# Two mixture-of-experts tile loops: the high and low parts of the down weights side by side, met by one product of 512 columns

## The chip, the cores and the metric

The program runs on one core of one Trainium2 chip. Its engines are TensorE (PE in the rows; PEld is its weight load, PEldq and PEq what its sequencer does by itself), VectorE (DVE), ScalarE (ACT), GpSimd (POOL) and SyncE (SP); each has an instruction stream of its own, and they meet at semaphores. The metric is the device time of one execution in microseconds, lower is better.

## The reference

Four layers, each with a normalised input and a normalised output that is added to a residual of 4 x 512 tokens by 256 features, in float32:

```
x = x + LN(scan(LN(x)))                 # state-space scan, 16 states
x = x + LN(moe_silu(LN(x)))             # 16 experts, 2 of them per token, H = 176, one shared expert
x = x + LN(attention(LN(x)))            # 32 heads of 8, 8 key heads
x = x + LN(moe_gelu(LN(x)))             # 16 experts, 2 per token, F = 128, two shared experts, with biases
```

Only the two expert layers are touched. For a token and each of its two experts, the silu layer computes `silu(x @ w1[e]) @ w2[e]`, and the gelu layer `(gelu(x @ g[e] + gb[e]) * (x @ w1[e] + b1[e])) @ w2[e] + b2[e]`. The results are weighted and added to those of the shared experts.

## The kernel before, in words

Both expert layers are built by one function, `sparse_moe`. After the gate, the sorting and the shared experts, it runs a loop over 47 tiles of 128 rows, the **tile loop**. A tile holds rows of tokens that all go to one expert, so the loop is unrolled over tiles, and the expert's weights are addressed by a register.

Products are made in float32r, a format that keeps the high part of a float32. Each factor is split into a high and a low part, and a product is the sum of three: high by high, low by high, high by low. For a tile g the work is, with the line numbers of the profile:

- GpSimd gathers the 128 rows by an indirect DMA into XG (L1044).
- TensorE turns them (`turn_x`, L893), ScalarE copies the high part (L1010), VectorE subtracts to get the low part (`x_low`, L1205).
- TensorE makes the up product of six matmuls (`up`, L906), in the gelu layer after one for the bias (L902).
- ScalarE applies silu (L1021), or gelu (L1017), in which case VectorE multiplies (`gated`, L1212).
- TensorE turns the result (`turn_h`, L916), ScalarE copies the high part (L1027), VectorE makes the low one (`h_low`, L1216).
- TensorE makes the down product (`down`, L930). In the silu layer the 176 hidden features are two halves of 88 (`nh` is 2), so that it has six matmuls of 256 columns: HTH by WDH, HTL by WDH, HTH by WDL, each for both halves. In the gelu layer `nh` is 1, and it has one matmul for the bias (L925) and three of 256 columns.
- VectorE copies the 256 columns of PSUM to TY (`y_copy`, L1223), and SyncE stores them (L1057).

Each engine walks the tiles in an order written out by hand, on TensorE (L942 is the load of the expert number):

```
for g in range(-2, NTILE + 1):
    if g + 2 < NTILE:
        expert[g + 2] = eng.value_load(eid[0:1, g + 2:g + 3], min_val=0, max_val=NE - 1)
        turn_x(g + 2)
    if 0 <= g + 1 < NTILE:
        up(g + 1, expert[g + 1])
    if 0 <= g < NTILE:
        turn_h(g)
    if 0 <= g - 1 < NTILE:
        down(g - 1, expert.pop(g - 1))
```

`value_load` reads one integer from SBUF into a register of TensorE's sequencer (TENSOR_LOAD in the rows), computes a range test (FUSED_REGOPS) and asserts it (SEQ_ASSERT). The sequencer also works out the address of each weight matrix (FUSED_REGOPS and ALU_OP at L906 and L930) and passes the semaphore waits. VectorE's order in a step is `x_low(g + 2)`, `gated(g + 1)` in the gelu layer, `h_low(g)`, `y_copy(g - 1)`. A down product alternates between the PSUM banks 7 and 4, TY has four buffers, XG four.

The high down weights lay in a place of their own (`w2_hi`, allocated with the layer; `w_down_hi` at 99872), the low ones elsewhere (`w2_lo` at 192000, `w_down_lo` at 192032).

Of the kernel before, what the change touches and what calls it, by code (L numbers as in the profile page):

```python
# [18 lines left out]
F32, F32R, BF16, U32 = mybir.dt.float32, mybir.dt.float32r, mybir.dt.bfloat16, mybir.dt.uint32  # L19
I32 = mybir.dt.int32  # L20
ACT, ALU, AX = mybir.ActivationFunctionType, mybir.AluOpType, mybir.AxisListType

P = 128
NB, L, D = 4, 512, 256
T = NB * L
NT, TB = T // P, L // P
KD = D // P
DR, NS = 128, 16
NE = 16
H0 = 176  # L30
J0 = -(-(NE + 1) * H0 // P)
SH = 2
E1 = NE + SH
# [5 lines left out]
SLOT = 32  # L39
NTILE = (2 * T - NE) // P + NE  # L40
# [29 lines left out]
def program(nc, a, out, ctx):  # L70
    def sb(stack, name, shape, dt=F32):
        return stack.enter_context(nc.sbuf_tensor(name, shape, dt))
# [10 lines left out]
    PS = ctx.enter_context(nc.psum_tensor("PS", [P, 8, BANK], F32))  # L83
# [33 lines left out]
    dve, act, pe, pool = nc.vector, nc.scalar, nc.tensor, nc.gpsimd  # L117
# [179 lines left out]
    def over(name, shape, dt, base, skip=0):  # L297

        return nc.alloc_sbuf_tensor_at(name, shape, dt, offset=base + skip)
# [32 lines left out]
    HALF = H0 // 2  # L332
    W2_AT = 192000
    W2L = over("w2_lo", [HALF, 2 * (NE + 1), D], F32R, W2_AT)
# [3 lines left out]
    with ExitStack() as s:  # L338
# [89 lines left out]
        with ExitStack() as s1:  # L428
# [5 lines left out]
            e = sb(s1, "e", [P, KD, T])  # L434
# [308 lines left out]
    def sparse_moe(s, region, layer, gelu, gate, WU_, WD_, HU, rows, halves, shared_need, first_lows, last_lows, chunks, ys, xs, bias_of=None, in_x=False):  # L743

        (WUH, WUL), (WDH, WDL) = WU_, WD_
        grouped = not gelu
        with ExitStack() as s0:
# [7 lines left out]
            TY = over(f"ty_{layer}", [P, 4, D], F32, base, 8192)  # L755
            TG = over(f"tg_{layer}", [P, 2, P], F32, base, 12288)
            nh = halves
# [9 lines left out]
            HTH, HTL = (over(f"ht{x}_{layer}", [P, 2, nh, P], F32R, shared_base, at_) for x, at_ in (("h", 4096), ("l", 8192)))  # L767
            gw = sb(s0, f"gate_w_{layer}", [P, KD, NE])
# [19 lines left out]
            eid = sb(s0, f"eid_{layer}", [P, NG_], I32)  # L788
# [3 lines left out]
            NU8 = NB * 2  # L792
            if gelu:
                b1raw, b2raw, b1p, b2p, OH, ohs, sbias = bias_of

            with nc.Block() as block:

                @block.tensor
                def _(eng):
# [6 lines left out]
                    for q in range(NB):  # L806
                        tok = slice(q * L, (q + 1) * L)
                        n = 0
# [110 lines left out]
                    def down(g, e):  # L919
                        eng.wait_ge(hl_ready.handle, hl_ready.at(g + 1))  # L920
                        if g >= 2:
                            eng.wait_ge(y_out.handle, y_out.at(g - 1))
                        to = PS[:, (7, 4)[g % 2], 0:D]
                        if gelu:
                            pe.matmul(to, OH[:, g:g + 1].to_broadcast([3 * SLOT, P]), b2p[:, :], start=True, stop=False)  # L925
                        n = 0
                        for h_, w_ in ((HTH, WDH), (HTL, WDH), (HTH, WDL)):
                            for j in range(nh):
                                at_ = bass.ds(e, 1) if nh == 1 else bass.ds(e * nh + j, 1)
                                ins = pe.matmul(to, h_[0:rows, g % 2, j, :], w_[:, at_, :].rearrange("p o d -> p (o d)"),  # L930
                                                start=n == 0 and not gelu, stop=n == 3 * nh - 1)
                                n += 1
                        ins.then_inc(y_psum.handle, 1)
# [5 lines left out]
                    expert = {}  # L939
                    for g in range(-2, NTILE + 1):  # L940
                        if g + 2 < NTILE:
                            expert[g + 2] = eng.value_load(eid[0:1, g + 2:g + 3], min_val=0, max_val=NE - 1)  # L942
                            turn_x(g + 2)
                        if 0 <= g + 1 < NTILE:
                            up(g + 1, expert[g + 1])
                        if 0 <= g < NTILE:
                            turn_h(g)
                        if 0 <= g - 1 < NTILE:
                            down(g - 1, expert.pop(g - 1))

# [109 lines left out]
                def _(eng):  # L1060
# [158 lines left out]
                    def y_copy(g):  # L1219
                        eng.wait_ge(y_psum.handle, y_psum.at(g + 1))  # L1220
                        if g >= 4:
                            eng.wait_ge(stored[g % 4].handle, stored[g % 4].at(16 * (g // 4)))
                        dve.tensor_copy(TY[:, g % 4, :], PS[:, (7, 4)[g % 2], 0:D]).then_inc(y_out.handle, 1)  # L1223
# [56 lines left out]
    with ExitStack() as s:  # L1280
        _, region = sb_base(s, "region0", [P, 3584])
        W1H, W2H = sb(s, "w1_hi", [P, KD, NE + 1, H0], F32R), sb(s, "w2_hi", [HALF, 2 * (NE + 1), D], F32R)
# [36 lines left out]
        sparse_moe(s, region, "silu", False, gate, (W1H, W1L), (W2H, W2L), H0, HALF, 2, 3, (0, 5, 6, 1, 2, 3, 4), (7, 8, 9, 10), chunks, ys0, xs0, in_x=True)  # L1319
# [3 lines left out]
    G_AT = {"region": 85536, "w_down_hi": 99872, "w_up_hi": 118304, "w_up_lo": 155168, "w_down_lo": 192032, "end": 210464}  # L1323
    WUH_, WUL_ = (over(f"w_up_{x}", [P, KD, E1, 2 * P], F32R, G_AT[f"w_up_{x}"]) for x in ("hi", "lo"))
    WDH_, WDL_ = (over(f"w_down_{x}", [P, E1, D], F32R, G_AT[f"w_down_{x}"]) for x in ("hi", "lo"))
# [577 lines left out]
    with ExitStack() as s:  # L1903
        _, region = sb_base(s, "region1", [P, 3584])
        assert region == G_AT["region"]
        sb(s, "weights_gelu", [P, (G_AT["end"] - G_AT["w_down_hi"]) // 4])
# [11 lines left out]
        n_loads_of["gelu"] = 2  # L1918

# [30 lines left out]
        sparse_moe(s, region, "gelu", True, gate, (WUH_, WUL_), (WDH_, WDL_), 2 * P, P, 1, N_UP + 1, (N_UP, N_UP + 1, N_UP + 2), (), chunks2, ys, xs,  # L1950
# [46 lines left out]
```

## Time and profile before

| what | value |
|---|---|
| time, median of 3 runs | 1413.32 us (1413.03 to 1413.43) |
| the profiled execution | 1413.42 us, of which the span of the trace is 1411.6 us |
| mean granted TensorE clock over the span | 0.872 of full speed |
| PE, PEld busy | 73%, 44% of the span |
| DVE, ACT, POOL busy | 70%, 51%, 32% of the span |
| silu tile loop | from about 430 to 537 us of the span |
| gelu tile loop | from about 1256 to 1355 us of the span |

The shares are over four layers with different limits, so they say little about the tile loops; the windows of the two loops do. Busy time of TensorE counts matmuls, which are pipelined and overlap, and the work of its sequencer is not counted as busy at all: it appears only where one asks for a line.

### The profile page before, as it was taken

The page shows a single profiled execution, that of the slowest core. Times are in us where ns is not written, and L with a number is a line of the kernel's source. Part 1 is how long each engine was busy: PE and PEld are TensorE (multiplying, and loading weights), DVE is VectorE, ACT ScalarE, POOL GpSimd, SP SyncE. Part 2 cuts the span into 40 slices and gives each one's busy share as a digit, 9 for nine tenths or more (in the row PEclk, how much of TensorE's full clock was granted, in tenths as well). Part 3 has the DMA queues.
Part 4 walks back from the last instruction along what each step waited for, and adds up shares of the span by engine and source line. Part 5 has one row for each costly group of instructions (what it writes and reads, how often), then busy time and mean ns, then how long its engine had stood idle before and what let it go on. Part 6 is the DMA issues. An engine that isn't in the chain of part 4 may idle for free. (4 is left out here: it accounts for less than half of the span.)

```text
span 1411.6 us, 19886 instructions
## 1 busy us (share of the span) xinstructions
PE 1036.2 (73%) x5294; PEld 623.0 (44%) x5294; DVE 992.4 (70%) x1952; ACT 724.5 (51%) x1453; POOL 445.6 (32%) x508
## 2 busy tenths in 40 slices
PE   1828887873679991164999999999999854988830
PEld 0302222221378881062555555555555342877720
DVE  5489999997765554853787878787778347746646
ACT  2746554636533441331576767676767576334322
POOL 4046666664013435442101010101010062034444
PEclk9959999997657996565999999999999975989975
DMA  6000000003302335106000000000000021014434
GB/s 162 0 0 0 1 0 0 0 0 88 119 16 83 124 114 172 45 0 156 8 23 15 22 15 22 15 22 15 22 15 23 1 71 60 1 57 128 128 94 127
DMA packets 60514, 69.39 MB, mean 49 GB/s; under 512 B 9708, under 2 KB 50274, under 8 KB 60450
## 3 DMA queue, kind: packets, MB, share of 16 engines
q1 hardware_dynamic: 52866, 47.89, 11.8%
q0 software_dynamic: 7584, 20.72, 5.0%
q8 instruction: 32, 0.52, 0.2%
q14 instruction: 32, 0.26, 0.1%
HBM read 39.48 MB, written 20.71 MB: 43 GB/s over the span
## 5 line engine op out<-in xcount | busy, mean ns | idle before, releaser
L1783 DVE TENSOR_REDUCE mx<-PS 128x1 f32<-128x512 f32 x512 | 326.7, 685 | 114.8 <-PE PS L1661 112.2
L1760 ACT ACTIVATE probs<-PS 128x512 f32<-128x512 f32 x512 | 277.8, 603 | 131.5 <-PE PS L1670 128.1
L1670 PE MATMUL PS<-qT_max,kT 128*128 128x512 f32 x512 | 223.8, 443 | 2.9 <-ACT qT_max L1750 0.7
L1661 PE MATMUL PS<-kT,qT 128*128 128x512 f32 x512 | 197.4, 411 | 15.1 <-issue 14.8
L720 POOL TENSOR_TENSOR hC<-h,Cb 128x1024 f32<-128x1024 f32 x64 | 150.5, 2352 | 81.0 <-DVE h L700 79.3
L1670 PEld LDWEIGHTS PS<-qT_max,kT 128*128 128x128 f32 x512 | 95.9, 189 | 134.1 <-ACT probs L1760 113.2
L1681 PE MATMUL PS<-probs,v_rows 128*32 128x512 f32 x1024 | 136.4, 604 | 13.8 <-DVE o L1806 13.1
L594 PE MATMUL PS<-hC,ident 128*128 128x512 f32 x256 | 130.2, 632 | 22.0 <-POOL hC L720 21.3
L700 DVE TENSOR_TENSOR_SCAN h<-dA,PS 128x1024 f32<-128x1024 f32 x64 | 145.6, 2276 | 0.0
L185 PE MATMUL PS<-ident,YN 128*128 128x128 f32 x128 | 34.6, 448 | 134.8 <-ACT YN L255 134.8
L1661 PEld LDWEIGHTS PS<-kT,qT 128*128 128x128 f32 x512 | 98.3, 193 | 38.6 <-issue 15.2
L1400 POOL MEMSET q_rows<- 128x32 f32 x30 | 3.8, 128 | 343.5 <-PE PS L1628 343.5
L656 ACT ACTIVATE dA<-dtT,Aneg 128x511 f32<-128x511 f32 (+1 forms) x128 | 83.8, 711 | 32.7 <-DVE h L700 32.7
L689 DVE TENSOR_TENSOR PS<-PS,uT 128x1024 f32<-128x1024 f32 x64 | 78.9, 1233 | 9.7 <-PE PS L578 6.2
L185 PEld LDWEIGHTS PS<-ident,YN 128*128 128x128 f32 x128 | 18.6, 204 | 150.1 <-ACT YN L255 150.1
L594 PEld LDWEIGHTS PS<-hC,ident 128*128 128x128 f32 x256 | 45.8, 195 | 78.0 <-POOL hC L720 43.1
L1044 POOL DMA_INDIRECT xg_silu<-xs_silu,gidx_silu x47 | 44.6, 949 | 109.8 <-PE PS L893 59.8
L1044 POOL DMA_INDIRECT xg_gelu<-xs_gelu,gidx_gelu x47 | 44.5, 946 | 105.8 <-PE PS L893 56.7
L578 PE MATMUL PS<-bc_stack,sel 96*128 (+1 forms) x128 | 40.9, 403 | 38.4 <-DVEq L682 26.2
L642 ACT ACTIVATE Cb<-PS 128x512 f32<-128x512 f32 x64 | 37.7, 589 | 29.8 <-PE PS L585 29.8
L1681 PEld LDWEIGHTS PS<-probs,v_rows 128*32 128x32 f32 x1024 | 20.5, 108 | 56.6 <-ACT probs L1760 41.9
L235 ACT ACTIVATE mv<-mv 128x4 f32<-128x4 f32 x16 | 3.2, 203 | 80.9 <-DVE mv L133 80.9
(369 smaller groups left out, 2145.9 us busy)
## 6 DMA issues: line engine op xcount, KB each, us to landing
kT<-k_turned SPq DMA_DIRECT2D x128, 64.0 KB, 2.0
ys_silu<-ty_silu SPq DMA_DIRECT2D x47, 128.0 KB, 1.7
ys_gelu<-ty_gelu SPq DMA_DIRECT2D x47, 128.0 KB, 1.7
w_lo_raw<-in_L_ffn_w SPq DMA_DIRECT2D x1, 2816.0 KB
w_lo_raw<-in_L_ffn_w SPq DMA_DIRECT2D x2, 1408.0 KB, 8.7
X<-in_L_attn_x SPq DMA_DIRECT2D x4, 512.0 KB, 5.5
x_silu<-X SPq DMA_DIRECT2D x1, 2048.0 KB, 7.5
xs_silu<-YN SPq DMA_DIRECT2D x1, 2048.0 KB, 7.5
```

Of the source, the lines that this page charges most:

```text
L185: ins = pe.transpose(half_bank(t)[:, k * P:(k + 1) * P], YN[:, t, k * P:(k + 1) * P], ident[:, :])
L594: ins = pe.matmul(PY, ident[:, :], hC[:, u % 4, n, :], start=(g == 0 and n == 0), stop=(g == NPAIR - 1 and n == GN - 1))
L656: ins = act.activation(dA[:, u % 4, n, 1:L], dtT[:, k, tok1], ACT.Exp, scale=Aneg[:, k, g * GN + n:g * GN + n + 1])
L689: dve.tensor_tensor(PD[:, u % 2, :, :], PB, uT[:, u // NPAIR, tok].unsqueeze(1).to_broadcast([P, GN, L]), ALU.mult)\
L700: dve.tensor_tensor_scan(h[:, u % 2, :, :].rearrange("p n l -> p (n l)"), dA[:, u % 4, :, :].rearrange("p n l -> p (n l)"), PD[:, u % 2, : ...
L720: pool.tensor_tensor(hC[:, u % 4, :, :], h[:, u % 2, :, :], Cb[:, g, :, :], ALU.mult)\
L1044: pool.indirect_dma_start(out=XG[:, g % 4, :], out_offset=None, in_=xs[:, :], in_offset=bass.IndirectOffsetOnAxis(ap=gidx[:, g:g + 1], axi ...
L1661: pe.matmul(PS[:, (NX * p + c) % MB, :], QT[:, p, i * P:(i + 1) * P], KT[:, p, h, :], start=True, stop=True).then_inc(s_ps.handle, 1)
L1670: pe.matmul(PS[:, SB0 + (NX * p + n) % SB, :], KT[:, p, h, k * P:(k + 1) * P], QM[:, p, :], start=True, stop=True)\
L1681: ins = pe.matmul(PS[h * SLOT:(h + 1) * SLOT, 6, :], Vs[:, p, k, :], PT[:, (TB * p + k) % PB_, h, :], start=k == 0 and p == 0, stop=k == T ...
L1760: act.activation(PT[:, (TB * p + k) % PB_, h, :], PS[:, SB0 + (NX * p + n) % SB, :], ACT.Exp, scale=float(HD) ** -0.5).then_inc(p_ready.ha ...
L1783: dve.tensor_reduce(mx[:, p, c:c + 1], PS[:, (NX * p + c) % MB, :], AX.X, ALU.max).then_inc(max_done.handle, 1)
```

## The change

The high and the low down weights of a layer become two halves of one allocation, `w2_both` as [88, 2, 34, 256] and `w_down_both` as [128, 2, 18, 256], high first in the silu layer and low first in the gelu layer (HI_AT tells which half is the high one). The product HTH by high and the one HTH by low become one matmul of 512 columns, into both halves of a PSUM bank; the bias product and HTL by high are added to the high half. The silu layer's six matmuls per tile become four (512, 256, 256, 512 columns), the gelu layer's four become three (512, 256 for the bias, 256). VectorE's copy of 256 columns becomes a `tensor_reduce` that adds the two halves. The load of the expert number stands at the end of the step, for the tile that the next step begins with. The allocations move accordingly: the gelu layer's small tiles begin at 99872 now, and its copy of the gate weights is left out, as nothing used it.

```diff
-    W2L = over("w2_lo", [HALF, 2 * (NE + 1), D], F32R, W2_AT)
+    G_AT = {"region": 85536, "small": 99872, "w_up_hi": 118304, "w_up_lo": 155168, "w_down_lo": 192032, "w_down_hi": 210464, "end": 228896}
+    W2_BYTES = 2 * (NE + 1) * D * 4
+    W2_BOTH = over("w2_both", [HALF, 2, 2 * (NE + 1), D], F32R, W2_AT - W2_BYTES)
+    W2H, W2L = (W2_BOTH[:, x, :, :] for x in range(2))
...
-                        to = PS[:, (7, 4)[g % 2], 0:D]
+                        to = PS[:, (7, 4)[g % 2], :].rearrange("p (x d) -> p x d", x=2)
+
+                        def of_expert(j):
+                            return bass.ds(e, 1) if nh == 1 else bass.ds(e * nh + j, 1)
+
+                        def both(j, start, stop):
+                            return pe.matmul(to, HTH[0:rows, g % 2, j, :], WDB[:, :, of_expert(j), :].rearrange("p x o d -> p x (o d)"), start=start, stop=stop)
+
+                        both(0, True, False)
                         if gelu:
-                            pe.matmul(to, OH[:, g:g + 1].to_broadcast([3 * SLOT, P]), b2p[:, :], start=True, stop=False)
-                        n = 0
-                        for h_, w_ in ((HTH, WDH), (HTL, WDH), (HTH, WDL)):
-                            for j in range(nh):
-                                at_ = bass.ds(e, 1) if nh == 1 else bass.ds(e * nh + j, 1)
-                                ins = pe.matmul(to, h_[0:rows, g % 2, j, :], w_[:, at_, :].rearrange("p o d -> p (o d)"),
-                                                start=n == 0 and not gelu, stop=n == 3 * nh - 1)
-                                n += 1
+                            pe.matmul(to[:, HI_AT, :], OH[:, g:g + 1].to_broadcast([3 * SLOT, P]), b2p[:, :], start=False, stop=False)
+                        for j in range(nh):
+                            ins = pe.matmul(to[:, HI_AT, :], HTL[0:rows, g % 2, j, :], WDH[:, of_expert(j), :].rearrange("p o d -> p (o d)"),
+                                            start=False, stop=nh == 1)
+                        for j in range(1, nh):
+                            ins = both(j, False, j == nh - 1)
                         ins.then_inc(y_psum.handle, 1)
...
-                    expert = {}
+                    def expert_of(g):
+                        return eng.value_load(eid[0:1, g:g + 1], min_val=0, max_val=NE - 1)
+
+                    expert = {0: expert_of(0)}
                     for g in range(-2, NTILE + 1):
                         if g + 2 < NTILE:
-                            expert[g + 2] = eng.value_load(eid[0:1, g + 2:g + 3], min_val=0, max_val=NE - 1)
                             turn_x(g + 2)
...
                         if 0 <= g - 1 < NTILE:
                             down(g - 1, expert.pop(g - 1))
+                        if g + 3 < NTILE:
+                            expert[g + 3] = expert_of(g + 3)
...
-                        dve.tensor_copy(TY[:, g % 4, :], PS[:, (7, 4)[g % 2], 0:D]).then_inc(y_out.handle, 1)
+                        bank = PS[:, (7, 4)[g % 2], :]
+                        dve.tensor_reduce(TY[:, g % 4, :], bank.rearrange("p (x d) -> p d x", x=2), AX.X, ALU.add).then_inc(y_out.handle, 1)
...
-    WDH_, WDL_ = (over(f"w_down_{x}", [P, E1, D], F32R, G_AT[f"w_down_{x}"]) for x in ("hi", "lo"))
+    WD_BOTH = over("w_down_both", [P, 2, E1, D], F32R, G_AT["w_down_lo"])
+    WDL_, WDH_ = (WD_BOTH[:, x, :, :] for x in range(2))
```

## Rows read from the trace of the kernel before

**Rows 1.** The page's chain of work that ended last, by line.
```profile
PE PS L906 3%; PE PS L893 1%; PE PS L819 1%; PE PS L930 1%; POOL xnT_hi L1270 1%; PE PS L849 1%; POOL xnT_lo L1270 1%; PE PS L811 1%; PE PS L855 1%; PE PS L902 0%; PE PS L916 0%; PE PS L925 0%; DVE YN L1253 0%; DMA xnT_lo<-ys_gelu,slot_of_token 0%; DVE sl_gelu L1067 0%
```
**Rows 2.** Windows, silu then gelu loop: length, busy by engine, PEclk, DMA share, GB/s.
```profile
444.40:527.20 82.80, 79.90 (x608) 70.96 (x609) 44.69 (x116) 37.37 (x114) 34.03 (x36) 1.00 0.38 121
1266.60:1347.00 80.40, 71.16 (x547) 63.09 (x548) 48.77 (x159) 32.35 (x117) 34.96 (x37) 1.00 0.40 128
```
**Rows 3.** Timeline of weight loads, one gelu tile: start, us, engine, line, idle before.
```profile
1301.78 0.20 PEld L893 LDWEIGHTS PS<-ident,xg_gelu 128*128 128x128 f32 x2 [0.47 <-issue]
...
1303.11 0.19 PEld L930 LDWEIGHTS PS<-w_down_hi,htl_gelu 128*128 128x128 f32 x1
1303.22 0.19 PEld L930 LDWEIGHTS PS<-w_down_lo,hth_gelu 128*128 128x128 f32 x1
1303.78 0.20 PEld L893 LDWEIGHTS PS<-ident,xg_gelu 128*128 128x128 f32 x2 [0.36 <-issue]
```
**Rows 4.** Line 942 in that tile: count, ns min/median/max, first and last start.
```profile
L942 PEldq TENSOR_LOAD <-eid_gelu x1: 436/436/436, 1302.9 to 1302.9; - x1
...
L942 PEldq SEQ_ASSERT  x1: 18/18/18, 1303.6 to 1303.6; - x1
```
**Rows 5.** Line 893's loads, two per tile, in the silu and the gelu loop.
```profile
L893 PEld LDWEIGHTS PS<-ident,xg_silu x78: 137/142/146, 444.4 to 527.2; 128*128 128x128 f32 x78
...
L893 PEld LDWEIGHTS PS<-ident,xg_gelu x80: 137/141/144, 1266.6 to 1347.0; 128*128 128x128 f32 x80
```
**Rows 6.** Line 942's load of the expert number in the two loops.
```profile
L942 PEldq TENSOR_LOAD <-eid_silu x41: 296/303/343, 441.4 to 528.6; - x41
...
L942 PEldq TENSOR_LOAD <-eid_gelu x41: 297/467/551, 1265.9 to 1348.1; - x41
```
**Rows 7.** Line 930's register operations in the silu loop, 440 to 530 us.
```profile
L930 PEldq FUSED_REGOPS  x82: 60/60/60, 440.9 to 528.2; - x82
L930 PEldq ALU_OP  x82: 32/32/32, 441.2 to 528.5; - x82
```
**Rows 8.** Line 930 in 482.61 to 482.63, then in 482.72 to 482.74 us.
```profile
L930 PEldq ALU_OP  x1: 32/32/32, 482.6 to 482.6; - x1
...
L930 PEldq ALU_OP  x1: 32/32/32, 482.7 to 482.7; - x1
```
**Rows 9.** VectorE by line, the loop's copy and the kernel's largest reduction: busy, mean ns.
```profile
L1223 DVE COPY ty_gelu<-PS 128x256 f32<-128x256 f32 x47 | 19.5, 415 | 0.4 <-PE PS L930 0.4
...
L1783 DVE TENSOR_REDUCE mx<-PS 128x1 f32<-128x512 f32 x512 | 326.7, 685 | 114.8 <-PE PS L1661 112.2
```
**Rows 10.** Timeline of VectorE, one gelu tile and the beginning of the next.
```profile
1302.68 0.42 DVE L1205 TENSOR_TENSOR txl_gelu<-PS,txh_gelu 128x256 fp32r<-128x256 f32 x1 [0.57 <-ACT txh_gelu L1010]
...
1303.80 0.42 DVE L1223 COPY ty_gelu<-PS 128x256 f32<-128x256 f32 x1
1304.67 0.42 DVE L1205 TENSOR_TENSOR txl_gelu<-PS,txh_gelu 128x256 fp32r<-128x256 f32 x1 [0.45 <-ACT txh_gelu L1010]
```
**Rows 11.** Three stores' issues (timeline of SyncE), each with line 942's load after it.
```profile
1265.47 0.33 SPq L1057 DMA_DIRECT2D ys_gelu<-ty_gelu  x1
L942 PEldq TENSOR_LOAD <-eid_gelu x1: 297/297/297, 1265.9 to 1265.9; - x1
...
1300.14 0.32 SPq L1057 DMA_DIRECT2D ys_gelu<-ty_gelu  x1
L942 PEldq TENSOR_LOAD <-eid_gelu x1: 546/546/546, 1300.8 to 1300.8; - x1
...
488.43 0.32 SPq L1057 DMA_DIRECT2D ys_silu<-ty_silu  x1
L942 PEldq TENSOR_LOAD <-eid_silu x1: 335/335/335, 489.3 to 489.3; - x1
```
**Rows 12.** Window behind the second of these issues, columns as in rows 2.
```profile
1301.14:1301.34 0.20, 0.20 (x4) 0.17 (x2) 0.05 (x1) 0.20 (x2) 0.19 (x1) 1.00 0.94 333
```
**Rows 13.** The chain of waits behind the last gelu tile.
```profile
1354.20 0.44 DVE ty_gelu L1223
```

More of the change, by code:

```diff
@@ L743, in sparse_moe @@
     def sparse_moe(s, region, layer, gelu, gate, WU_, WD_, HU, rows, halves, shared_need, first_lows, last_lows, chunks, ys, xs, bias_of=None, in_x=False):
-        (WUH, WUL), (WDH, WDL) = WU_, WD_
+        (WUH, WUL), (WDH, WDL, WDB, HI_AT) = WU_, WD_
         grouped = not gelu
@@ L767, in sparse_moe @@
             HTH, HTL = (over(f"ht{x}_{layer}", [P, 2, nh, P], F32R, shared_base, at_) for x, at_ in (("h", 4096), ("l", 8192)))
-            gw = sb(s0, f"gate_w_{layer}", [P, KD, NE])
+            gw = None if gelu else sb(s0, f"gate_w_{layer}", [P, KD, NE])
             gh, gl = sb(s0, f"gate_hi_{layer}", [P, KD, NE], F32R), sb(s0, f"gate_lo_{layer}", [P, KD, NE], F32R)
@@ L792, in sparse_moe @@
             NU8 = NB * 2
+            assert nc.sbuf_base <= (G_AT["w_up_hi"] if gelu else W2_AT - W2_BYTES), nc.sbuf_base
             if gelu:
@@ L1281, in program @@
         _, region = sb_base(s, "region0", [P, 3584])
-        W1H, W2H = sb(s, "w1_hi", [P, KD, NE + 1, H0], F32R), sb(s, "w2_hi", [HALF, 2 * (NE + 1), D], F32R)
+        W1H = sb(s, "w1_hi", [P, KD, NE + 1, H0], F32R)
         W1L, W1_raw = sb_low(s, "w1_lo", [P, KD, NE + 1, H0])
@@ L1318, in program @@
         boundary("scan_to_silu", y_src, True, make_pe=make_y, split=(XH, XL), loads=loads, yq_at=region, more_act=weights_high)
-        sparse_moe(s, region, "silu", False, gate, (W1H, W1L), (W2H, W2L), H0, HALF, 2, 3, (0, 5, 6, 1, 2, 3, 4), (7, 8, 9, 10), chunks, ys0, xs0, in_x=True)
+        sparse_moe(s, region, "silu", False, gate, (W1H, W1L), (W2H, W2L, W2_BOTH, 0), H0, HALF, 2, 3, (0, 5, 6, 1, 2, 3, 4), (7, 8, 9, 10), chunks, ys0, xs0, in_x=True)
         w_early.base += 32
-    G_AT = {"region": 85536, "w_down_hi": 99872, "w_up_hi": 118304, "w_up_lo": 155168, "w_down_lo": 192032, "end": 210464}
     WUH_, WUL_ = (over(f"w_up_{x}", [P, KD, E1, 2 * P], F32R, G_AT[f"w_up_{x}"]) for x in ("hi", "lo"))
-    WDH_, WDL_ = (over(f"w_down_{x}", [P, E1, D], F32R, G_AT[f"w_down_{x}"]) for x in ("hi", "lo"))
+    WD_BOTH = over("w_down_both", [P, 2, E1, D], F32R, G_AT["w_down_lo"])
+    WDL_, WDH_ = (WD_BOTH[:, x, :, :] for x in range(2))
     WD_raw = over("w_down_lo_raw", [P, E1, D], F32, G_AT["w_down_lo"])
@@ L1905, in program @@
         assert region == G_AT["region"]
-        sb(s, "weights_gelu", [P, (G_AT["end"] - G_AT["w_down_hi"]) // 4])
         b1p, b2p = (sb(s, f"b{n}_parts", [3 * SLOT, D], BF16) for n in (1, 2))
@@ L1918, in program @@
         n_loads_of["gelu"] = 2
+        assert nc.sbuf_base <= G_AT["w_up_hi"]
         def clear(eng):
@@ L1948, in program @@
                  more_act=down_high)
-        sparse_moe(s, region, "gelu", True, gate, (WUH_, WUL_), (WDH_, WDL_), 2 * P, P, 1, N_UP + 1, (N_UP, N_UP + 1, N_UP + 2), (), chunks2, ys, xs,
+        sparse_moe(s, region, "gelu", True, gate, (WUH_, WUL_), (WDH_, WDL_, WD_BOTH, 1), 2 * P, P, 1, N_UP + 1, (N_UP, N_UP + 1, N_UP + 2), (), chunks2, ys, xs,
                    bias_of=(b1_raw, b2_raw, b1p, b2p, OH, ohs, sbias))
```

## The prediction

> **What bounds the kernel now.** I read the page's chain first, to see whether the touched lines are on it at all, then the two tile loops as windows, then one tile of TensorE, and last the sequencer's own instructions line by line. The chain [rows 1] runs through L906, L893, L930 and L916, so the tile loops lie on the path. The windows [rows 2] show TensorE busy for 79.90 of 82.80 us and 71.16 of 80.40 us at full clock, which looks like a loop bound by matmuls. One tile says otherwise [rows 3]: the last two weight loads of the down product start 0.11 us apart, so the next tile's first load could start at about 1303.33; it starts at 1303.78, and the idle time before it is put down to "issue". What fills the gap are instructions that count as busy on no engine [rows 4]: the load of the expert number starts at 1302.9 and takes 0.436 us, then come the range test, the assert at 1303.6 and a wait that is already met, 0.42 us from the load's end to 1303.78. From 1301.78 to 1302.9 the sequencer works through the addresses and waits of the tile. So 1.13 + 0.44 + 0.42 = 1.99 us is the whole tile (1301.78 to 1303.78): TensorE's sequencer is never idle, and it, not the array, sets the period. The mean period is 2.18 us in the silu loop and 2.06 us in the gelu loop (527.2 - 444.4) / 38 and (1347.0 - 1266.6) / 39 [rows 5]. What the change is worth is therefore counted in instructions of the sequencer and in the time of that load, and not in matmuls.
>
> **The matmuls.** The columns stay (1536 per silu tile, 1024 per gelu tile); two pairs of weight load and matmul go in the silu loop, one in the gelu loop. A pair of 256 columns comes every 0.11 us though its weight load takes 0.19 us [rows 3], so the load already runs beside the matmul before it, and nothing is left to save by dropping it; the array has the gap above to spare. I take nothing.
> The Trainium skill, in "TensorE: Matmul & The Clock Gate", section "The mechanism", says that a weight load overlaps matmuls in flight only when it goes to another row group. These loads all fill the same rows, so by that rule the pairs would be serial and each dropped load would return its time; the 0.11 us pitch disagrees. It is rival 5.
>
> **The expert number.** The load is moved from ahead of `turn_x(g + 2)` to behind `down(g - 1)` of the step before, for tile g + 3. Between those two places stands nothing: in both kernels TensorE's stream is down, load, turn_x, up, turn_h, down. I take 0; it passes no DMA and no wait.
>
> **The addresses.** In a silu tile the down product has four register operations: two FUSED_REGOPS for the two halves in the high weights and two ALU_OPs that add the base of the low weights to them (82 of each in 41 tiles) [rows 7]. HTH and HTL by the high weights share a register already, since there are two FUSED_REGOPS for four matmuls. With one allocation and the high half first, the address of `both(j)` is the address of half j of the high weights, so it is shared too and the two ALU_OPs go. The price of one: it takes 32 ns, but the two stand 0.11 us apart (0.09 to 0.13 by the two windows that hold them) [rows 8], and the sequencer is the bound. 2 x 0.11 = 0.22 us per tile, 41 tiles, **9.0 us**. Ends: 2.6 us by their own 32 ns, 10.7 us by 0.13. I take the pitch because a sequencer that is never idle pays it. Behind it nothing is late: the array needs 16 pairs of about 0.11 us per tile, 1.8 us, under the new 1.96. In the gelu tile there are two addresses before (high, low) and two after (both, high), with the bias product moved behind the first: 0, at most 0.02 us per tile either way, 0.8 us.
>
> **The load's own time.** Its median is 0.303 us in the silu loop and 0.467 in the gelu loop [rows 6]. The stores say why [rows 11]: issued 0.68 us after a store of TY, it took 0.546; after 0.89 us, 0.335; both ended 1.22 us after the store's issue. After 0.40 us it took 0.297. In between the store's packets fill the DMA engines (94% busy, 333 GB/s) [rows 12]. So a load that meets this burst waits for its end, and one that starts 0.4 us after the issue is through before it.
> The reduction moves the issue. It reads 512 elements per partition where the copy read 256: 0.685 instead of 0.415 us [rows 9], 0.27 us later. A gelu load at 0.68 comes to 0.41, the harmless case, and when its tile is shorter, nearer still. A silu load at 0.89 comes to 0.89 - 0.27 - 2 x 0.22 = 0.18 (the load stands two ALU_OPs earlier in its tile, and the tile before it is shorter by them): harmless too, but at 0.62 if the ALU_OPs stay. So the gelu load falls to 0.30: 0.164 us per tile by the medians, of which I take 0.15 because some loads are at 0.30 already (the least is 0.297); 41 tiles, **6.2 us**. Ends: 7.0 us from 0.467 to 0.297, and a loss of 5.5 us (rival 3).
>
> **VectorE.** The 0.27 us lies in its queue ahead of the next `x_low`, behind which nothing else waits at once. Between the copy's end (1304.22) and that `x_low` (1304.67) it has 0.45 us [rows 10], which covers 0.27 and a tile shorter by 0.15, barely. Without that cover, all 0.27 would be on the path. The bank is waited for two tiles later, TY has four buffers: no wait is added. Only after the last tile is it bare (there the copy is on the chain [rows 13]): 0.27 in each of two loops, **0.5 us** lost.
> The Trainium skill, in "VectorE: DVE Perf Modes", section "Rules for kernel authors", speaks against this edit: a reduction on the hot path runs at the plain rate and is the slowest operation of the engine. The 0.685 us agrees on the rate; by that rule a loop bound by VectorE would lose 0.27 us in each of 82 tiles, 22 us. It is rival 4.
>
> The rest (places in SBUF, start and stop flags, the dropped buffer) adds and removes no instruction.
>
> **The sum.** 9.0 + 6.2 - 0.5 = 14.7 us. The profiled execution took 1413.42 us, 1.8 more than its span and 0.1 more than the median, so 1398.7 us.
>
> **The rivals.**
> 1. Only the addresses pay, and the gelu load stays at its 0.467 because something else than the store slows it: 1413.4 - 9.0 + 0.5 = 1404.9. For it: few pairs of issue and load carry the reason. Against: both slow ones end at the same 1.22 us.
> 2. The change does not do what the shared allocation suggests: the address with two halves gets a register of its own and four operations stay in the silu tile. Then its load stands 0.62 us behind the issue, in the burst. With the end fixed at 1.22, and each longer load pushing the next one back by as much, 1.22 - 0.62 = 0.60 settles where load = 0.60 - (load - 0.303), at 0.45: 0.15 x 41 = 6.0 us lost, 6.2 gained in the gelu loop, 0.5 lost at the ends: 1413.7, no change. For it: the low weights' address is not shared now [rows 7]. Against: it is a different base now.
> 3. Slower: the load meets the burst wherever it stands within 1.22 us of the issue. The same balance in the gelu loop (distance 0.75 now, 0.32 after, counted with a load of 0.303) gives a load of 0.60, 0.135 x 41 = 5.5 us lost; in the silu loop (0.17) 0.68, 0.37 - 0.22 = 0.15 x 41 = 6.2 lost: 1413.4 + 11.7 + 0.5 = 1425.6. It decides if a load within 0.4 us of the issue is hit. Against: 0.297 at 0.40.
> 4. Slower: VectorE becomes the bound, because pairs 256 elements apart are read at half the rate: 2 x 0.54 + 0.15 = 1.22 us. From 0.42 + 0.45 = 0.87 on (0.71 with the shorter tile) it is late; 0.35 passed on whole in 82 tiles is 29 us, less 15.2 gained, plus 1.6 at the ends: 1429. For it: no row has such a stride. Against: `x_low` makes what is used a step later, so that a delay need not pass on.
> 5. The weight loads are serial after all: (2 + 1) x 0.19 x 41 = 23 us, 1390. Against: the 0.11 us pitch.
>
> **How the numbers follow.** Forecast 0.70 (1395 to 1402), rival 1 0.10, rival 2 0.08, rival 3 0.05, rival 4 0.03, rival 5 0.04. Faster 0.84, no change within 0.2% (2.8 us, what a measurement can tell) 0.08, slower 0.08. The range of 1393 to 1408 holds the forecast and rival 1 and leaves 0.2 out.
>
> **What would show it.** Right: in the silu loop no ALU_OP at the down product's line, 82 FUSED_REGOPS, and a period of 1.96; in the gelu loop the load's median at 0.30 and a period of 1.90; stores issued 0.2 to 0.4 us ahead of the load; a reduction of 0.685 us. Wrong: ALU_OPs that stay, a load over 0.4 us in either loop, idle time of TensorE put down to VectorE, or a down product whose matmuls of 512 columns come more than 0.23 us apart.

## The result, and the profile after

The changed kernel takes **1396.99 us** (median, 1396.14 to 1398.18) beside 1413.38 us (1413.03 to 1414.12) of the kernel before on the same chip: a ratio of 0.9887, with a 95% interval of 0.9874 to 0.9899, 16.4 us less. Beside other kernels on another chip the ratio was 0.9875 (0.9858 to 0.9891), below. The forecast was 1398.7 us, range 1393 to 1408. The profiled execution took 1397.1 us, its span 1395.3 us.

The first view is that of the line of `value_load` (L950 after, L942 before), first in the silu loop and then in the gelu loop, with the count, the ns (minimum, median, maximum) and the first and last start. These rows answer to [rows 6]:

```profile
L950 PEldq TENSOR_LOAD <-eid_silu x41: 295/302/311, 442.3 to 520.0; - x41
...
L950 PEldq TENSOR_LOAD <-eid_gelu x41: 296/300/312, 1255.8 to 1331.6; - x41
```

41 loads are 40 tiles, so these rows give the periods as well. Silu: (520.0 - 442.3) / 40 = 1.94 us, where the same 41 loads before gave (528.6 - 441.4) / 40 = 2.18. Gelu: 75.8 / 40 = 1.895, before 82.2 / 40 = 2.056. The gelu load fell from a median of 0.467 us to 0.300 and its maximum from 0.551 to 0.312; the silu load's maximum fell from 0.343 to 0.311. In 40 tiles that is 9.5 us and 6.4 us, 15.9 of the 16.3 by which the span became shorter: nearly the whole gain lies in the two tile loops.

The second view is that of the sequencer's register operations at the two lines of the down product in the silu loop (L933 for the wide product, L939 for the low half), which answer to [rows 7]:

```profile
L933 PEldq FUSED_REGOPS  x41: 60/60/60, 443.9 to 521.6; - x41
...
L939 PEldq FUSED_REGOPS  x42: 60/60/60, 442.1 to 521.8; - x42
```

No ALU_OP stands at either line: four register operations per silu tile became two.

The third view is the timeline of VectorE in a gelu tile (start, us, engine, line, operation, and the idle time ahead of it in brackets), which answers to [rows 10]:

```profile
1288.71 0.28 DVE L1230 TENSOR_TENSOR htl_gelu<-PS,hth_gelu 128x128 fp32r<-128x128 f32 x1
1288.91 0.68 DVE L1238 TENSOR_REDUCE ty_gelu<-PS 128x256 f32<-128x512 f32 x1
1289.68 0.42 DVE L1219 TENSOR_TENSOR txl_gelu<-PS,txh_gelu 128x256 fp32r<-128x256 f32 x1
```

The reduction takes 0.68 us, and `x_low` starts at 1289.68 with no idle time named. Of the 0.45 us that stood between the copy and `x_low` before, 1289.68 - 1288.91 - 0.68 = 0.09 is left.

The fourth view puts a store's issue (SyncE's timeline) beside the load behind it, which answers to [rows 11]:

```profile
1291.52 0.32 SPq L1071 DMA_DIRECT2D ys_gelu<-ty_gelu  x1
L950 PEldq TENSOR_LOAD <-eid_gelu x1: 300/300/300, 1291.8 to 1291.8; - x1
...
471.10 0.32 SPq L1071 DMA_DIRECT2D ys_silu<-ty_silu  x1
L950 PEldq TENSOR_LOAD <-eid_silu x1: 302/302/302, 471.4 to 471.4; - x1
```

Both loads now start about 0.3 us behind the issue (medians of the last 41: 0.24 silu, 0.32 gelu) where they started at 0.96 and 0.75 before.

The loops as windows, silu then gelu (length, busy time by engine, PEclk, DMA share, GB/s), answer to [rows 2]:

```profile
442.28:519.97 77.69, 77.69 (x567) 67.97 (x565) 55.94 (x122) 39.45 (x121) 35.89 (x38) 1.00 0.43 135
1255.77:1331.56 75.79, 73.62 (x524) 59.90 (x523) 60.51 (x162) 33.23 (x120) 35.62 (x38) 1.00 0.44 138
```

VectorE works for 60.51 of 75.79 us in the gelu loop, where it worked for 48.77 of 80.40. Read alone, this row would say that the change moved work onto an engine that has little to spare, and the row's PE that the array is full. Neither sets the period yet, as the experiments show.

### The profile page after: what moved, and what is told of

Its sections match the earlier page's. It is cut to its first block and busy times, and to the rows that moved or that the text cites. A ratio compares the mean times of both kernels' runs of the same rounds, so it can differ in the third digit from the quotient of the medians.

```text
span 1395.3 us, 19510 instructions
## 1 busy us (share of the span) xinstructions
PE 1031.3 (74%) x5153; PEld 608.2 (44%) x5153; DVE 1014.0 (73%) x1952; ACT 724.6 (52%) x1453; POOL 445.3 (32%) x508
```

## The experiments

The theory that the runs test: TensorE's sequencer sets the period of both loops, an address costs its pitch of 0.11 us, and the load is slow only where it meets the packets of the store issued ahead of it. Below, a load that a store makes longer than 0.30 us is called hit, and any other one free. The rivals: the load is slow for another reason (its place in SBUF, the gelu loop itself), the matmuls pay, or the longer reduction costs.

All times, with the mean periods over the last 41 loads of each loop (for the fourfold load over its last ten, which are 36 tiles). Each ratio is to the kernel before on the same chip (1412.3 to 1413.4 us), with its 95% interval.

| kernel | us | ratio | silu period, load (median) | gelu period, load (median) |
|---|---|---|---|---|
| before | 1413.38 | 1 | 2.18, 0.303 | 2.056, 0.467 |
| after | 1396.99 | 0.9887 (0.9874 to 0.9899) | 1.94, 0.302 | 1.895, 0.300 |
| reduction alone | 1410.52 | 0.9986 (0.9974 to 0.9997) | 2.29, 0.413 | 1.914, 0.300 |
| after, copy | 1411.05 | 0.9989 (0.9975 to 1.0003) | 2.10, 0.478 | 2.054, 0.483 |
| after, four addresses | 1412.08 | 0.9997 (0.9981 to 1.0013) | 2.285, 0.356 | 1.895, 0.300 |
| after, one address less in gelu | 1392.81 | 0.9856 (0.9833 to 0.9878) | 1.94, 0.302 | 1.792, 0.301 |
| before, load ahead of down | 1406.29 | 0.9951 (0.9931 to 0.9971) | 2.169, 0.301 | 1.915, 0.302 |
| before, store later | 1405.48 | 0.9934 (0.9912 to 0.9957) | 2.17, 0.300 | 1.914, 0.301 |
| after, copy, load ahead of down | 1398.29 | 0.9901 (0.9883 to 0.9918) | 1.941, 0.302 | 1.910, 0.301 |
| after, four addresses, load ahead of down | 1408.33 | 0.9970 (0.9959 to 0.9982) | 2.192, 0.300 | 1.911, 0.300 |
| after, again | 1395.33 | 0.9875 (0.9858 to 0.9891) | 1.94, 0.302 | 1.895, 0.300 |
| after, no range test | 1379.10 | 0.9751 (0.9717 to 0.9785) | 1.784, 0.301 | 1.635, 0.301 |
| after, one load for four tiles | 1379.00 | 0.9752 (0.9721 to 0.9783) | 1.787 | 1.634 |
| before, no range test | 1384.99 | 0.9796 (0.9765 to 0.9827) | 1.993, 0.411 | 1.623, 0.300 |

### The change taken apart

**The reduction alone**, in the kernel before:

```diff
-dve.tensor_copy(TY[:, g % 4, :], PS[:, (7, 4)[g % 2], 0:D])
+bank = PS[:, (7, 4)[g % 2], :]
+dve.tensor_reduce(TY[:, g % 4, :], bank.rearrange("p (x d) -> p d x", x=2), AX.X, ALU.add)
```

> The kernel before, with the reduction over 512 elements in place of the copy and nothing else; the second half of the bank that it adds is whatever stands there, so the sum is not the reference's. Theory (TensorE's sequencer sets the period, and the load of the expert number is slow only where it meets a store's packets): the store is issued 0.27 us later in both loops. The gelu load, at 0.75 us behind the issue before, falls from 0.467 to 0.30 (6.2 us gained); the silu load, at 0.957, comes to about 0.7, meets the packets and rises from 0.303 to about 0.43 (0.13 x 41 = 5.3 us lost); 0.5 lost at the two ends. Time within 2 us of before, 1411.5 to 1414.5, with periods of about 2.30 (silu) and 1.90 (gelu). Rival (the gelu load became faster for another reason, such as the new place of the weights): the gelu load stays at 0.467 and the silu load at 0.303, time 1413.9. Rival (the longer reduction is passed on by VectorE): 0.27 x 82 = 22 us lost, 1435.

It took 1410.52 us, 1.8 less than before, and the two loops went opposite ways, as the theory has it. The rows of `value_load`'s line:

```profile
L942 PEldq TENSOR_LOAD <-eid_silu x41: 299/413/559, 442.7 to 534.3; - x41
...
L942 PEldq TENSOR_LOAD <-eid_gelu x41: 296/300/312, 1269.8 to 1346.4; - x41
```

The gelu load fell to 0.300 with the weights and the matmuls of before, which leaves the reduction alone as its cause. The silu load rose from 0.303 to 0.413, and its period from 2.18 to 2.29. VectorE passed on nothing: 22 us were the rival's price.

**The copy in place of the reduction**, in the kernel after (the diff above, reversed):

> The kernel after, with the copy of 256 elements in place of the reduction: the two halves are not added, which leaves that part of the computation out. Theory: the two register operations of the silu tile are still gone, and its load, 0.24 us behind the issue after, comes to 0.51 and is still through (0.51 + 0.30 = 0.81) before the packets that start about 0.83 us behind an issue: silu period 1.94. The gelu load comes back to about 0.7 us behind the issue and to 0.45 us: gelu period 2.04. Sum 1397.0 + 6 = 1403 to 1405. If the silu load at 0.51 is hit already, it settles at 0.507 and 8 us more are lost: 1412. Rival (the gelu load is faster for the new place of the weights or the order of the matmuls): the gelu load stays at 0.30 and the time falls by the 0.5 us of the two ends, 1396.5. Rival (the reduction costs VectorE time on the path): faster than after by more than 1 us.

It took 1411.05 us: the first figure (1403 to 1405) was missed, and the alternative named behind it (1412) came true. The gelu load is slow again (0.483), as expected. But the silu loop, with its two addresses gone, was hit as well. Store issues and loads of five tiles, in order of time:

```profile
450.90 0.32 SPq L1071 DMA_DIRECT2D ys_silu<-ty_silu  x1
L950 PEldq TENSOR_LOAD <-eid_silu x1: 300/300/300, 451.4 to 451.4; - x1
...
454.72 0.32 SPq L1071 DMA_DIRECT2D ys_silu<-ty_silu  x1
L950 PEldq TENSOR_LOAD <-eid_silu x1: 303/303/303, 455.1 to 455.1; - x1
...
456.62 0.32 SPq L1071 DMA_DIRECT2D ys_silu<-ty_silu  x1
L950 PEldq TENSOR_LOAD <-eid_silu x1: 393/393/393, 457.2 to 457.2; - x1
...
458.53 0.32 SPq L1071 DMA_DIRECT2D ys_silu<-ty_silu  x1
L950 PEldq TENSOR_LOAD <-eid_silu x1: 527/527/527, 459.2 to 459.2; - x1
...
460.65 0.32 SPq L1071 DMA_DIRECT2D ys_silu<-ty_silu  x1
L950 PEldq TENSOR_LOAD <-eid_silu x1: 478/478/478, 461.4 to 461.4; - x1
```

From 445.6 to 455.1 the loads start 0.38 to 0.49 us behind the issue and take 0.30. At 457.2 it starts 0.58 behind and takes 0.393, at 459.2 it starts 0.70 behind and takes 0.527. A load that is hit lengthens its tile, and the longer tile moves the load further behind the issue; all 33 loads from 457.2 on take 0.37 us or more. My 0.51 + 0.30 = 0.81 left 0.02 us to the packets at 0.83, less than the tiles differ among themselves. What moved the load from 0.43 to 0.58 between two tiles is open.

So **neither half of the change is worth more than 2 us alone, and both together are worth 16**: the addresses bring the silu load to a place where it is hit unless the store goes out later, and the later store hits the silu load unless the addresses are gone.

**Four register operations in the silu tile**, in the kernel after:

```diff
-ins = pe.matmul(to[:, HI_AT, :], HTL[...], WDH[:, of_expert(j), :]...
+ins = pe.matmul(to[:, HI_AT, :], HTL[...], (WDH if gelu else WDL)[:, of_expert(j), :]...
```

> The kernel after, but in the silu loop the product of the low halves of h reads the low weights and not the high ones, so that no address is shared and four register operations stand in the tile, as before; low times low replaces low times high, which leaves that part of the computation out. Theory: two operations of 0.124 us return (0.25 x 41 = 10 us), and the load moves from 0.24 to about 0.74 us behind the store's issue, where it meets the packets and takes about 0.39 instead of 0.30 (3.7 us): 1397 + 14 = 1411, silu period 2.27, gelu unchanged. Without the meeting: 1407 with the load at 0.30. Rival (the matmuls that went pay in the silu loop, or the shared form of the product): the two operations are hidden, 1397 to 1399.

All four register operations are of one kind here:

```profile
L933 PEldq FUSED_REGOPS  x86: 42/54/65, 442.1 to 537.6; - x86
...
L939 PEldq FUSED_REGOPS  x82: 46/58/69, 444.6 to 536.0; - x82
```

The kernel took 1412.08 us, with the matmul shapes, the weights' places and the reduction of the kernel after. The silu period is that of the reduction alone (2.285 and 2.29), so the wide product gives back nothing without the addresses. The gelu loop, untouched, kept 1.895.

**One address less in the gelu tile**, the same edit with `(WDL if gelu else WDH)`:

> The kernel after, but in the gelu loop the product of the low halves of h reads the low weights, whose address the first product has computed already: one ALU_OP less per gelu tile, no matmul more or less. Low times low replaces low times high, which leaves that part of the computation out. Theory (the sequencer is the bound, an operation costs its pitch): 0.112 us x 41 = 4.6 us gained, 1392.4, gelu period 1.78. Rival (after the change the gelu loop is bound by VectorE, which works for 1.68 of 1.89 us, or by the array): the operation is hidden, 1397 (within 1 us). Rival (an operation costs its own 32 ns): 1.3 us gained, 1395.7.

In the gelu loop of the kernel after, the wide product's line (L933) and the low half's (L939) have an ALU_OP each; here only the first is left:

```profile
L939 PEldq ALU_OP  x42: 32/32/32, 1257.5 to 1334.5; - x42
...
L933 PEldq ALU_OP  x42: 32/32/32, 1258.4 to 1331.3; - x42
```

It took 1392.81 us, and the gelu period fell by 1.895 - 1.792 = 0.103 us: an operation that takes 32 ns costs 0.10. The gelu loop after the change is therefore bound neither by the array nor by VectorE.

### The place of the load, by itself

**The load ahead of the down product**, in the kernel before (same instructions, other order):

```diff
 for g in range(-2, NTILE + 1):
     ...
+        if g + 3 < NTILE:
+            expert[g + 3] = expert_of(g + 3)
         down(g - 1, expert.pop(g - 1))
```

> The kernel before, with one thing moved: the load of the expert number (with its test and its assert) stands ahead of the down product of its step and not behind it. Same instructions, same number, other order; copy and weights as before. Theory (a load is slow only from 0.55 to 0.93 us behind a store's issue, by the loads of the six traces so far): the load leaves that stretch in both loops, the gelu load falls from 0.467 (mean 0.446) to 0.30, the silu load stays at 0.30; 0.145 x 41 = 6.0 us gained, 1406 to 1407 beside 1412.3 to 1413.4, periods 2.17 (silu) and 1.91 (gelu). Rival (the slow load belongs to the gelu loop, its place in SBUF or its neighbours, and not to the store): load 0.45, time as before. Rival (the later down product delays what follows by its 0.8 us on the chain between tiles): slower than before.

**The store later**, in the kernel before (one wait more on SyncE, nothing on the other engines):

```diff
 eng.wait_ge(y_out.handle, y_out.at(g + 1))
+if g + 4 < NTILE:
+    eng.wait_ge(xl_ready.handle, xl_ready.at(g + 5))
 eng.dma_start(ys[g * P:(g + 1) * P, :], TY[:, g % 4, :])
```

> The kernel before, with one wait more on SyncE: each store of a tile's y is issued only when VectorE has finished the x_low behind the copy, 0.87 us later; nothing changes on the four other engines. Theory (the place of the load behind the store's issue decides): the gelu load comes from 0.755 to about 0 or to 1.95 us behind the nearest issue before it, the silu load from 0.957 to about 0.1; both free, the gelu load at 0.30, 6.0 us gained, less 0.9 at the end of either loop at most: 1406 to 1408. Rival (what slows the gelu load is something else at that place of the tile): load 0.467, 1412 to 1414.

They took 1406.29 and 1405.48 us. One moves the load and leaves the store, the other moves the store and leaves the load; in both the gelu load is at 0.30 and the gelu period at 1.914 to 1.915. This settles the gelu term: the distance between the two decides, whichever is moved. In the first for both loops, in the second for the gelu loop:

```profile
L940 PEldq TENSOR_LOAD <-eid_silu x41: 296/301/312, 437.4 to 524.2; - x41
...
L940 PEldq TENSOR_LOAD <-eid_gelu x41: 297/302/312, 1259.6 to 1336.2; - x41
...
L942 PEldq TENSOR_LOAD <-eid_gelu x43: 297/301/312, 1262.4 to 1342.6; - x43
```

The loads of before, after and ten of these kernels, sorted by their distance from the last store's issue, show one law. Of 318 loads that start up to 0.523 us behind the issue none took over 0.318 us, and the last of them was through at 0.82. The next starts at 0.572 and is hit. The 180 that start at 0.65 to 0.90 end at 1.22 in the median, with 0.54 us for those at 0.65 to 0.70 and 0.34 at 0.85 to 0.90. From 0.95 on a load takes 0.30 again (one of 0.355 apart).

That the store's packets as such hold the load is not shown, and these traces narrow it from two sides. Busy DMA engines alone do no harm: a load that ran while a gather's packets (the queue q0) filled 63% of them took 0.302 us, and of 304 loads with a share over one half by that queue, and next to none by the store's, none took over 0.316. Nor do all of the store's packets: a load that started 0.98 us behind an issue (473.17, in the kernel before) ran while the store's packets (q1) filled 78%, and took 0.302 too. In each pair the first line is the load and the second the queue's packets in its 0.30 us (number, MB, share of the 16 engines):

```profile
L940 PEldq TENSOR_LOAD <-eid_gelu x1: 302/302/302, 1267.3 to 1267.3; - x1
q0 software_dynamic: 18, 0.07, 62.8%
...
L942 PEldq TENSOR_LOAD <-eid_silu x1: 302/302/302, 474.2 to 474.2; - x1
q1 hardware_dynamic: 93, 0.08, 78.2%
```

All 35 loads that started 0.95 to 1.1 us behind the issue took 0.296 to 0.313, and [rows 12], the stretch of 94%, lies 1.00 to 1.20 behind its issue, the place where such loads run. So what decides is the load's place behind the issue, which the two moves above show; what holds a hit load until 1.22 is open, and a smaller store wasn't tried.

**The copy, with the load ahead of the down product**, and **four addresses, with the load ahead of it**, both in the kernel after, and the kernel after unchanged beside them:

> The kernel after, with the copy of 256 elements in place of the reduction (the two halves are not added, which leaves that part of the computation out) and the load of the expert number ahead of the down product of its step. Theory (the reduction serves only to move the store's issue away from the load; here the load is moved away instead): both loads at 0.30, periods 1.94 and 1.90, both gains without the reduction: 1396 to 1398, some 14 us below the copy in place with the load where it was (1411.05). Rival (the reduction itself is needed for the gain, by what it does on VectorE or in PSUM): 1411.

> The kernel with four register operations in the silu tile (low times low in place of low times high there, which leaves that part of the computation out), and the load of the expert number ahead of the down product of its step. Theory: the load is out of the packets, so only the price of two FUSED_REGOPS is left between this and the kernel after: 2 x 0.124 x 41 = 10 us, 1407, silu period 2.19 with a load of 0.30, gelu 1.90. Rival (an operation costs little once the load is free): 1397 to 1400.

> The kernel after, unchanged, beside the two others on one chip: 0.9887 of the kernel before (1397), periods 1.94 and 1.90.

The copy with its load moved took 1398.29 us, 12.8 less than the copy with the load where it was: nearly all that the reduction gives is the distance that it makes. The kernel is still 3.0 us above the unchanged one beside it (1395.33), of which the gelu period (1.910 beside 1.895) explains 0.6; in the profiled executions the rest lies ahead of the silu loop, whose last 41 loads begin at 441.3 beside 438.6. The reduction costs no time in the loop either, since its gelu period is 1.910 with the copy and 1.911 with the reduction (the kernel with four addresses). Between the same two kernels stands the price of two addresses with every load free: 2.192 - 1.941 = 0.251 us per silu tile, 10.0 us by the times (the reduction is no part of it: the kernel after again, with it, has 1.94). And the six matmuls of before, with their load moved, gave a silu period of 2.169 beside 2.192 for the four wide and narrow ones with as many register operations: the matmuls gain nothing in the silu loop.

### Where the next bound lies

**No range test and no assert**, in the kernel after:

```diff
-return eng.value_load(eid[0:1, g:g + 1], min_val=0, max_val=NE - 1)
+return nc.values_load(eid[0:1, g:g + 1], engines=[mybir.EngineType.PE], min_val=0,
+                      max_val=NE - 1, skip_runtime_bounds_check_because="...")
```

> The kernel after, without the range test and the assert behind the load of the expert number; the number is the same. In the trace of after these two take 0.286 us of the sequencer (0.209 and 0.077). Theory A (the sequencer is the bound and the next bound is near): the silu loop has an array that idles for only some 0.05 to 0.1 us per tile (1.94 to 1.86), the gelu loop a VectorE that works for 1.675 us per tile (1.895 to 1.70): 3 + 8 = 11 us gained, 1386. Rival B (nothing else is near): 0.286 x 82 = 23.5 us, 1373.5, periods 1.65 and 1.61. Rival C (array or VectorE is the bound already after the change): 1397.

**One load of four registers every fourth tile**, without the test as well:

> The kernel after, without the range test and the assert, and with one load of four expert numbers every fourth tile instead of one load per tile: 0.36 us of the sequencer less in three of four tiles. Theory A (with the range test gone, array and VectorE are the bounds): within 3 us of the kernel without the range test, 1383 to 1387, periods 1.84 and 1.70. Rival B (the sequencer is the bound still): 0.27 x 82 = 22 us below that kernel, 1352 to 1364.

**The kernel before without the test:**

> The kernel before, without the range test and the assert behind the load of the expert number. Theory: 0.286 us less per tile by the sequencer. The gelu load comes from 0.755 to below 0.55 us behind the issue, is free (0.30), and the period falls from 2.056 to about 1.65, where the array binds (16.5 us gained); the silu load comes from 0.957 into the packets, at 0.67 it settles at 0.43, and the period falls from 2.18 to 2.0 (7 us gained): 1389, some 3 us above the kernel after without the test. Rival (the change's gain stands by itself, whatever the sequencer does): 16 us above the kernel after without the test.

The first took **1379.10 us**, 33.5 less than before: it beats both kernels, and the number it loads is the same (VectorE clamps it to NE - 1 where it makes it). My figure was 1386; the periods of 1.784 and 1.635 lie between theory A (1.86 and 1.70) and rival B (1.65 and 1.61). I had put VectorE at 1.675 us per gelu tile by adding up its operations; the timeline of the kernel after shows operations that start before the one ahead has ended (1288.71 + 0.28 is later than 1288.91), so a sum of durations overstates a tile. At the period of 1.635 it still waits for ScalarE, 0.21 to 0.23 us in each of 40 tiles, so it is not the bound:

```profile
1289.88 0.29 DVE L1227 TENSOR_TENSOR th_gelu<-PS,tg_gelu 128x128 f32<-128x128 f32 x1 [0.21 <-ACT tg_gelu L1032]
```

The fourfold load, with still less for the sequencer to do, gained nothing more (1379.00): from here on the sequencer is not the bound. In both kernels the matmuls of a silu tile start at the same distances within 0.02 us, which speaks for the array, but no run took work from it.

The third shows what the wide product does to the array. A silu tile's down product, from the first of its matmuls to the next tile's `turn_x`, in the kernel before without the test:

```profile
471.00 0.48 PE L930 MATMUL PS<-w_hi,hth_silu 88*128 x2
471.32 0.40 PE L930 MATMUL PS<-w_hi,htl_silu 88*128 x2
471.55 0.40 PE L930 MATMUL PS<-w_lo,hth_silu 88*128 x2
471.86 0.41 PE L893 MATMUL PS<-ident,xg_silu 128*128 128x128 f32 x2
```

and in the kernel after without it:

```profile
470.87 0.47 PE L933 MATMUL PS<-w_both,hth_silu 88*128 x1
471.18 0.39 PE L939 MATMUL PS<-w_both,htl_silu 88*128 x2
471.41 0.40 PE L933 MATMUL PS<-w_both,hth_silu 88*128 x1
471.64 0.38 PE L897 MATMUL PS<-ident,xg_silu 128*128 128x128 f32 x2
```

Starts 0.32 and 0.23 apart in the one, 0.31 and 0.23 in the other: a wide matmul of 512 columns takes as long as two of 256 with a weight load more. The last step (0.31 against 0.23) is put down to the sequencer, which has more addresses and a slow load (0.411) in the first; no run shows it by itself. What the change is still worth without the test, 5.9 us by the times, lies in the silu loop (1.993 and 1.784); its gelu periods are nearly the same (1.623 and 1.635).

The Trainium skill, in "TensorE: Matmul & The Clock Gate", section "The mechanism", lets a weight load overlap matmuls in flight only when it goes to another row group. These loads fill the same rows, and dropping two of them per tile left the steps as they were, so these traces disagree: by that rule each would have returned its 0.19 us.

## The prediction's steps, what held and what missed

- **The bound** (the sequencer): shown, by the address less in the gelu tile (0.103 us) and by the missing test (0.16 and 0.26 us per tile before something else binds).
- **The matmuls** (0): shown for the silu loop, by the steps above. One sign that I had named against the forecast was badly chosen: the wide matmul and the one behind it are 0.31 us apart, over the 0.23 that I had called wrong. Two narrow ones in its place take the same 0.32, so the sign told nothing.
- **The expert number** (0): with the distance to the store as the thing that decides, a move of the load is far from nothing in general (6 us in the kernel before). Here it passed no instruction, and the load's place changed by the reduction and the addresses alone. That the order of the stream is the same was read in the code and not run by itself.
- **The addresses** (9.0 us, 0.22 per tile): 0.251 by the two kernels with free loads, whose two operations are FUSED_REGOPS; 0.238 between before and after, of which 0.007 are the few silu loads that were hit before (mean 0.309, then 0.302). Over 41 tiles the silu period gave 9.7 us, 9.5 of them the addresses', where I had 9.0: the pitch was 0.115, not 0.11.
- **The load** (6.2 us, 0.15 per tile): the gelu period fell by 0.161 us, 6.6 in 41 tiles. The load's mean explains 0.145 of it (0.446, then 0.301). The other 0.016 are not the load's: the reduction alone, whose gelu load is just as free, stands at 1.914, 0.019 above the kernel after. They came with the rest of the change in the gelu tile, where I had allowed 0.02 either way; which part makes them is open. The end at 1.22 us, read from two stores, held for all loads between 0.65 and 0.90. That a load which meets the burst waits for the burst's end did not hold as I wrote it: loads that start 0.95 to 1.1 us behind the issue run in its midst and are free. The harmless side was cut too short at 0.40 us: it reaches to 0.523.
- **The balance of rival 2** (a load that is hit pushes the next one back; 1413.7 at a load of 0.45) was nearly what four addresses did: 1412.1 at a median of 0.356 and a mean of 0.395.
- **VectorE** (hidden): 0.09 us of the 0.45 are left in the gelu loop. At the tail the chain holds the reduction for 0.70 us where [rows 13] has 0.44 for the copy:

```profile
1337.52 0.70 DVE ty_gelu L1238
1338.24 1.70 DMA ys_gelu<-ty_gelu
```

That is 0.26 us in this loop, of the 0.5 that I had taken for both.
- **What the sum hid**: it adds 9.0 and 6.2 as if each stood alone. They do not. The copy in place keeps the first term's cause and loses both terms, since the silu load is hit then. The forecast held because the load's new place (0.18 us forecast, 0.24 measured) was worked out with both edits in; rival 1, which kept the 9.0 without the 6.2, had no kernel that came near its 1404.9 by leaving the reduction out.

The 1.7 us between 1398.7 and 1397.0 are the two loops' excess, 0.7 + 0.4, and 0.6 that no step names; the kernel's own runs lie 2.0 us apart.

## What to carry to other kernels

In a loop of short matmuls whose weights are addressed by a register, count the sequencer's instructions first: here an address recorded as 32 to 60 ns cost 0.10 to 0.125 us, and a checked load of one integer 0.59 us (0.30 for the load, 0.29 for its test and assert), while TensorE looked busy for 88 to 100% of every window of the two loops. Check a value once where it is made, load it ahead, and let products share addresses. And find out where such a load stands behind each DMA's issue: a shift of 0.2 us, by an edit on another engine, can take back all that another edit gives, so two edits have to be priced together.

## What the runs showed of the hardware

A load from SBUF to a register of TensorE's sequencer takes 0.295 to 0.318 us when it starts up to 0.523 us behind the issue of a 128 KB store, and ends about 1.22 us behind it when it starts between 0.65 and 0.90. I had not expected one loop to run on one side of this edge first and then on the other, with 1.90 us from store to store ahead of it (454.72 to 456.62) and 2.12 behind it (458.53 to 460.65). One load of four registers took a median of 0.33 us, hardly more than one of a single register. A reduction of 512 elements in pairs that lie 256 apart took 0.68 us, no more than the kernel's reduction of 512 neighbours (0.685 [rows 9]).
